# Three stage borders of a four-stage kernel: who spreads, who loads, and what goes first

**Profile.** How to read it: one execution, slowest core, us unless ns; L and a number is a source line. 1 busy time by engine, 2 the same in 40 slices (tenths; PEclk the granted TensorE clock), 3 DMA queues, 4 the chain that set the end, 5 groups by cost and what they waited for, 6 DMA issues and landing times. The chain is left out here.

```text
span 4358.0 us, 106169 instructions
## 1 busy us (share of the span) xinstructions
PE 3810.0 (87%) x39573; PEld 2687.7 (62%) x39573; DVE 3596.5 (83%) x7969; ACT 2798.6 (64%) x5651; POOL 2885.4 (66%) x2913
## 2 busy tenths in 40 slices
PE   1002699999999999999999999999999998889998
PEld 1001377765777667775677756777477775667776
DVE  8989599988999889997999979999799986653334
ACT  2001588866888678885788858887588874543334
POOL 5955599966999479993999929998399970000000
PEclk7555799999999999999999999999999998989999
DMA  0010111111111111111111111111011110000000
GB/s 22 0 38 20 56 37 40 41 56 30 41 41 38 49 35 41 41 41 41 44 37 41 41 41 45 41 41 61 20 41 41 41 31 22 1 6 10 10 10 24
DMA packets 82229, 147.40 MB, mean 34 GB/s; under 512 B 30618, under 2 KB 54356, under 8 KB 79828
## 3 DMA queue, kind: packets, MB, share of 16 engines
q1 hardware_dynamic: 81748, 140.97, 11.0%
HBM read 33.91 MB, written 6.29 MB: 9 GB/s over the span
## 5 line engine op out<-in xcount | busy, mean ns | idle before, releaser
L794 POOL TENSOR_TENSOR b_qk<-b_qk,b_m 128x512 f32<-128x512 f32 x768 | 973.9, 1277 | 328.6 <-DVE b_m L1410 319.3
L801 POOL TENSOR_TENSOR b_qk<-b_qk,b_rn 128x512 f32<-128x512 f32 x768 | 776.6, 1042 | 79.4 <-DVE b_rn L1432 69.3
L887 PE MATMUL b_PQ<-b_wqkv,b_xst 128*128 128x512 f32 x1536 | 791.7, 598 | 37.8 <-POOL b_xst L789 23.6
L1407 DVE TENSOR_TENSOR b_qk<-b_PQ,b_tab 128x512 f32<-128x512 f32 x768 | 529.1, 689 | 111.9 <-ACT b_sq L1173 96.2
L1209 ACT COPY b_PTz<-b_PT 64x512 f32<-64x512 f32 x768 | 443.8, 578 | 239.4 <-PE b_PT L929 234.7
L1173 ACT ACTIVATE b_sq<-b_PQ 128x512 f32<-128x512 f32 x768 | 459.9, 599 | 175.0 <-DVE b_ss L1415 117.5
L905 PEld LDWEIGHTS b_PT<-identf,b_qk 128*128 128x128 f32 x3072 | 370.3, 141 | 318.8 <-issue 293.5
L1410 DVE TENSOR_TENSOR b_m<-b_PQ,b_tab 128x512 f32<-128x512 f32 x768 | 523.1, 681 | 0.0
L1415 DVE TENSOR_REDUCE b_ss<-b_sq 128x8 f32<-128x512 f32 x768 | 503.4, 676 | 0.0
L905 PE MATMUL b_PT<-identf,b_qk 128*128 128x128 f32 x3072 | 472.8, 277 | 3.8 <-ACT b_qTz L1181 2.2
L1181 ACT COPY b_qTz<-b_PT 64x512 f32<-64x512 f32 x768 | 441.2, 574 | 16.2 <-PE b_PT L905 11.5
(11 more groups left out here) (284 smaller groups left out, 7229.8 us busy)
## 6 DMA issues: line engine op xcount, KB each, us to landing
b_VS<-b_V SPq DMA_DIRECT2D x192, 384.0 KB, 3.5
b_VS<-b_V SPq DMA_DIRECT2D x192, 128.0 KB, 3.4
b_wqkv<-in_L_ffn_Wqkv_dram SPq DMA_DIRECT2D x6, 1536.0 KB, 8.3
b_tab<-in_rot_dram SPq DMA_DIRECT2D x6, 1024.0 KB, 8.5
d_w<-in_L_ffn_W_dram SPq DMA_DIRECT2D x32, 128.0 KB, 2.1
b_wo<-in_L_ffn_Wo_dram SPq DMA_DIRECT2D x6, 512.0 KB, 4.1
a_X<-in_L_attn_x_dram SPq DMA_DIRECT2D x1, 2048.0 KB, 7.9
x<-a_V SPq DMA_DIRECT2D x1, 2048.0 KB, 6.3
```

Source lines behind the costliest of these rows:

```text
L794: pool.tensor_tensor(x, x, m2[:, c % 2, :], ALU.add).then_inc(summed, 1)
L801: pool.tensor_tensor(x, x, rn[:, j % 2, 8 * c:8 * c + 8].unsqueeze(2).broadcast_to([P, 8, DH]), ALU.mult)\
L887: pe.matmul(PQ[c % 2][:, :], xst[:, j % 2, :], wqkv[:, c * 512:(c + 1) * 512], start=True, stop=True)\
L1407: dve.tensor_tensor(qk[:, j % 2, c * 512:(c + 1) * 512].rearrange("p (h d) -> p h d", d=DH), src, ctab, ALU.mult)
```

**Old kernel.**

| what | value |
|---|---|
| time, median of 3 runs | 4348.81 us (4348.29 to 4357.59) |
| profiled execution, its time / its span | 4360.05 / 4358.0 us |
| busy: PE, DVE, ACT, POOL | 3810.0, 3596.5, 2798.6, 2885.4 us |
| last spread of stage A ends | 455.46 us |
| layer 0: issue of wqkv / of the table / the scale loads all issued | 456.12 / 456.60 / 461.49 us |
| first statistics of stage C start | 3654.94 us |
| maxima of the second image start | 3733.87 us |

**Reference program.**

```python
# A: delta-rule scan over time, 16 heads of 8
rk = l2norm(h per head); wk = rk one step earlier; v = h @ Wv.T
S = S + wk (v - wk S) * beta;  o = (rk S) * gate;  f = o @ Wo.T
# B: 6 layers
for i in range(6):
    x = local_attention(shift_tokens(x) @ Wqkv[i], window 32,
            q, k: l2norm, times q_scale / k_scale, rotary with scale) @ Wo[i] + x
    x = geglu_ffn(layernorm(shift_tokens(x)) * ln_g + ln_b) + x
# C: causal attention, one head of 128
a = softmax(tril(q k^T / sqrt(128)));  f = a @ v
# D: 16 experts, the best 3 of a softmax gate, relu MLPs 128 -> 256 -> 128
```

**Patch.** At the end of A, ScalarE spreads the first five groups and VectorE the last three, and each of the eight groups has a bank of its own (`LAST`), so that TensorE no longer waits for a spread. In B, the scale loads of layer 0 are issued by ScalarE's queue, the mask's load comes after the table's, and in the head of layer 0 VectorE multiplies the table, so that GpSimd stages the columns without it; layers 1 to 5 keep SyncE and GpSimd. In C, the second layer norm's seeds come behind the copies of V, its `end` behind the first block's maxima, and the third's `begin`, seeds and `end` go into the loop over blocks.

```diff
+        LAST = PT + [PV[0], PV[1]] + [ZP[:, k * BANK:(k + 1) * BANK] for k in range(4)]
+        DVE_SPREAD = 5
+        def spread(g):
+            x = LAST[g][:, :].rearrange("p (u b c) -> p u b c", u=4, b=B)
+            for a in range(2):
+                r = slice(HALF * a, HALF * a + HALF)
+                yield XA[r, :, a:a + T].rearrange("p b (c l) -> p l b c", l=L)[:, 4 * g:4 * g + 4], x[r]
...
                 pe.wait_ge(xn1_ready, g + 1)
-                if g >= 2:
-                    pe.wait_ge(xa_ready, g - 1)
-                turn(xn, g, g)
+                if g == 0:
+                    pe.wait_ge(v_ready, 3 * NG)
+                    pe.wait_ge(ph_dve, L + 1)
+                turn(xn, g, LAST[g])
...
-            for g in range(NG):
+            for g in range(DVE_SPREAD):
                 act.wait_ge(turned, 2 * NG + g + 1)
...
+                for dst, src in spread(g):
+                    act.copy(dst, src)
...
+            for g in range(DVE_SPREAD, NG):
+                dve.wait_ge(turned, 2 * NG + g + 1)
+                for dst, src in spread(g):
+                    dve.tensor_copy(dst, src)
...
+        def load_scales(eng, l):
...
                 sp.dma_start(tab[:, :, :, :], rot_dram).then_inc(tab_in, 16)
...
+                if l > 0:
+                    load_scales(sp, l)
...
+            load_layer(0)
             sp.dma_start(mask[:, :, :], mask_dram).then_inc(mask_in, 16)
-            load_layer(0)
...
             def head(l):   # GpSimd
...
+                if l > 0:
+                    pool.wait_ge(tab_in, value(pool, (l + 1) * (16 * 9)))
+                    pool.tensor_tensor(tab[:, :, :, :], tab[:, :, :, :],
+                                       svec[:, :, :].unsqueeze(1).broadcast_to([P, NJ, 4, DH]), ALU.mult).then_inc(tab_ready, 1)
...
         def _(act):
+            load_scales(act, 0)
...
             def head(l, g8):   # VectorE
...
+                if l == 0:
+                    dve.wait_ge(tab_in, 16 * 9)
+                    dve.tensor_tensor(tab[:, :, :, :], tab[:, :, :, :],
+                                      svec[:, :, :].unsqueeze(1).broadcast_to([P, NJ, 4, DH]), ALU.mult).then_inc(tab_ready, 1)
...
-                    if k < len(beside):
-                        seeds(beside[k])
+                    if k == 0 and beside:
+                        seeds(beside[0])
...   # the copies of V
-                for n in beside[2:]:
+                for n in beside[1:2]:
                     seeds(n)
...   # in ScalarE's loop over blocks
+                    if i == 3:
+                        for n in beside[2:]:
+                            seeds(n)
...   # VectorE
-                for n in BESIDE[b]:
+                first, second, third = BESIDE[b][0:1], BESIDE[b][1:2], BESIDE[b][2:3]
+                for n in first:
                     begin(n)
                     end(n)
+                for n in second:
+                    begin(n)
...
                 maxima(b, 0)
+                for n in second:
+                    end(n)
                 maxima(b, 1)
                 for i in range(NJ):
                     block_of(b, i)
+                    for n in third:
+                        if i == 1:
+                            begin(n)
+                        elif i == 2:
+                            end(n)
```

More of the change, by code:

```diff
@@ L186, in stage_a @@
         terms_ready = sem("a_terms_ready")
-        bv_ready, scanned, o_dve, o_pool, x1_ready, xn1_ready, xa_ready = (
+        bv_ready, scanned, o_dve, o_pool, x1_ready, xn1_ready = (
             sem("a_bv_ready"), sem("a_scanned"), sem("a_o_dve"), sem("a_o_pool"), sem("a_x1_ready"),
-            sem("a_xn1_ready"), sem("a_xa_ready"))
+            sem("a_xn1_ready"))
         block = ctx.enter_context(nc.Block())
@@ L354, in _, with turn @@
             pe.wait_ge(wT_ready, 1)
-            def turn(src, g, k):
+            def turn(src, g, bank):
                 for u in range(4):
-                    ins = pe.transpose(PT[k % 2][:, u * P:(u + 1) * P], src[:, 4 * g + u, :], identf[:, :])
+                    ins = pe.transpose(bank[:, u * P:(u + 1) * P], src[:, 4 * g + u, :], identf[:, :])
                 ins.then_inc(turned, 1)
@@ L376, in _ @@
                     pe.wait_ge(xT_ready, g - 1)
-                turn(xn, g, g)
+                turn(xn, g, PT[g % 2])
                 if g >= 1:
@@ L385, in _ @@
                     pe.wait_ge(xT_ready, NG + g - 1)
-                turn(O, g, g)
+                turn(O, g, PT[g % 2])
                 pe.wait_ge(xT_ready, NG + g + 1)
@@ L695, in there @@
             return (j >= 0 or not first) and (j < NJ or not last)
+        def load_scales(eng, l):
+            at = lambda w: w[bass.ds(l, 1)]
+            for t, (src, lo) in enumerate([(q_scale, 0), (q_scale, 1), (k_scale, 0), (k_scale, 1)]):
+                for a in range(2):
+                    f = (a + lo) % 2
+                    eng.dma_start(svec[:, t, a * DH // 2:(a + 1) * DH // 2],
+                                  at(src)[0, f * DH // 2:(f + 1) * DH // 2].partition_broadcast(P)).then_inc(tab_in, 16)
         @block.sync
@@ L852, in head @@
                 n8 = counts(pool, l * NBLK, 1, 2, 4)
-                pool.wait_ge(tab_in, value(pool, (l + 1) * (16 * 9)))
-                pool.tensor_tensor(tab[:, :, :, :], tab[:, :, :, :],
-                                   svec[:, :, :].unsqueeze(1).broadcast_to([P, NJ, 4, DH]), ALU.mult).then_inc(tab_ready, 1)
+                if l > 0:
+                    pool.wait_ge(tab_in, value(pool, (l + 1) * (16 * 9)))
+                    pool.tensor_tensor(tab[:, :, :, :], tab[:, :, :, :],
+                                       svec[:, :, :].unsqueeze(1).broadcast_to([P, NJ, 4, DH]), ALU.mult).then_inc(tab_ready, 1)
                 stage(n8, 0, l, 0, True)
```

**Estimate beforehand.** Three borders (end of A, start of B, stage C) were taken to bind serially, so time taken from their chains carries to the end. 5 + 10 + 8 = 23 us off gave 4326 us, from 4319 to 4336.

**Outcome.** New time over old: 0.9952, so close to no change.

The changed kernel took 4334.0 us as the median of 6 runs (4326.26 to 4338.92), the kernel before 4355.16 us beside it (6 runs, 4348.29 to 4360.46). The ratio is 0.9952 with a 95% interval of 0.9938 to 0.9966: faster by 21 us, at least 15 and at most 27. The profiled execution of the changed kernel took 4330.74 us, its span is 4328.8 us.

What follows compares the result with a forecast made beforehand.

Steps and rivals of the forecast that it cites:

- End of A: End of stage A: with five groups left ScalarE ends near 449.2 us, VectorE's halves at 448.4 to 451.4; 5 us off.
- Start of B: Head of stage B: scales on another queue, product on VectorE at about 466.5 us, first chunk at 468.8, 10 us earlier.
- scales that land no sooner: Fallback for B's head: if the scales land no sooner, the shorter product and early columns still give 5.5 us.
- The forecast's 2.2 us for the product: B's table product on VectorE: some 2.2 us long, estimated from 0.69 us for a quarter as many elements.
- Images of C: Stage C: values first gives about 2 us in each of three images; the first image gains 5, returns 3; together 8.
- The reason given for these three images: Stage C, second image: ScalarE copies V's first half at 3731.83 us behind second seeds, though ready at 3729.25; values first gains 2.
- The way to a slower kernel: Scale packets delay weights and table by 20 us at B's start, third seeds stall C's blocks: about 4358 us; slower 0.02.

**Why the prediction was right, and where its terms were off.**

The forecast was 4326 us (4319 to 4336), 23 us off the 4348.8 us of three runs. Measured: 4334.0 against 4355.2 us, 21 us off. The main cause is that three chains, one behind the other, each got shorter: by about 4.7 us at the end of A, 5.5 us at the first chunk of B and 10.9 us in the images of C, 21.1 together.

That these add up to the 21 measured does not prove the split. B as a whole, from its start to ScalarE's table load at C's front, took 3195.4 us before and 3183.2 to 3188.1 us in the six kernels that kept its changed head, which is more than 5.5 us; and with A, the product and C put back one at a time the kernel took 5.8, 9.9 (a single run) and 13.0 us longer, 28.7 together. The surplus is not accounted for. Stages whose code is the same everywhere vary too: the time from D's table load to the end was 524.9 to 530.1 us.

The total was met partly by luck: B's first chunk gained 4.5 us less than forecast and C's images 2.9 us more. Of the 8 us by which 4334.0 lies above 4326, 6 come from the base, since the three runs were that much faster than the later median.

- **End of A: 5 us forecast, 4.7 measured.** VectorE took the last three groups in 6.16 us and the spreads ended at 450.76 instead of 455.46. With A alone put back, B started 4.5 us later and the kernel took 4339.8 us, 5.8 more than with the whole change. As forecast.
- **Start of B: 10 us forecast, 5.5 measured at the first chunk.** VectorE's first chunk of q and k waits for the table times the scales, so for the eight small scale loads. The step that failed is that the scales, once on ScalarE's queue, would let the product start near 466.5 us on the old time axis, 10.8 us into the stage. It started 15.50 us into the stage, as before (15.56), again released by the last scale load; that it began at 466.54 us is only A's shift. With the scales put back on SyncE's queue the product started at 15.03 us, so the queue is worth nothing here. The scales shared the transfer engines with bulk loads issued sooner: with the output and feed-forward weights held until the scales had landed, the product started at 13.03 us. The Trainium skill says in "DMA: Bandwidth & Descriptors", section "Issuing engines are not separate DMA queues", that issuing from several engines saves only the sequencer's time; this case's 15.03 against 15.50 us agrees. What did bring the 5.5 us is what the forecast named for scales that land no sooner, to the tenth: 2.29 us on VectorE in place of 4.49 on GpSimd, and columns, projection and squares done ahead. (The forecast's 2.2 us for the product does not follow from the row it names: four times 0.69 is 2.8.) With the product put back on GpSimd the first chunk came 23.10 us into the stage again. By the first logarithm of the seeds for the norms of q and k the head had gained 6.9 us (33.59 instead of 40.49 us into the stage). The other 1.4 us go with TensorE's clock in the projections that follow the first chunk: several took 1.06 us each before where the changed kernel ran them at 0.59. A kernel with the changed B, altered only in stage C, lost them too (35.05 us), so they are not steadily the change's.
- **Images of C: 8 us forecast, 10.9 measured.** The four images, from the first copy of q to stage D's table load, took 144.4 and 145.4 us with the order of before (in two kernels) and 132.3 to 137.2, 134.0 on average, with the changed order (in five). With C alone put back the kernel took 4347.0 us, 13 more than with the whole change. For the first image the forecast had 5 us off ahead of the first exp and 3 returned by the third layer norm in the loop, numbers that it worked out from no row; both came out, 12.8 to 7.6 us up to the first exp and 26.3 to 29.7 us behind it. The mis-sized term is images two to four: 2 us each, 6 together, where the three took 105.4 us before, 96.6 in the changed kernel and 95.5 in four others with its order, 9 to 10 us less. The third alone gave 3.6 (36.09 to 32.52 us).
- **The reason given for these three images was half of it.** The forecast put their gain down to V's copy going ahead of the second seeds. With that kept, but the second layer norm's roots ahead of the first maxima, the third image took 35.37 us and images two to four 104.9: no gain to speak of. In the second image before, VectorE had finished the roots only 1.27 us ahead of the maxima (the end of the last root at 3732.60, the maxima at 3733.87; 2.39 us in the third image, where the clock was lower), so V's copy alone could bring the maxima forward by no more than that. Nor could the roots' place alone help, by the same profile: those maxima waited for the scores and not for the roots. No run moved the roots with V's copy left late. So the two moves pay together: one brings the scores sooner, the other lets VectorE take them at once.
- **What the forecast left out is TensorE's clock.** In images two to four before, TensorE waited 3.20 us inside V's projection for that copy, and the granted clock from q's copy to the first exp was 0.83 to 0.95. Where it was still 0.95 there, in the second image, it was 0.68 in the blocks behind it (3734.72 to 3744.00 us). In the changed kernel the wait is 0.73 us and the clock up to the first exp 1.00 (2.4 GHz). With V early but the roots first, TensorE waited 2.73 us for the first exp instead, and the clock fell to 0.64 and 0.81 in the blocks behind it. So a third image whose first exp came 1.76 us later ended 2.85 us later, some 1.1 us more. The changed kernel's own second image shows the same price: up to its first exp it equals the third, but its next blocks ran at 0.82 instead of 1.00, and it took 33.63 instead of 32.52 us.
- **The way to a slower kernel did not come up.** The scale packets delayed the table's landing from 8.2 to 9.8 us after its issue, not by 20, and nothing waited for the table.

The profiles overstate the gain: their spans differ by 29.2 us. The front of C, from ScalarE's table load to the first copy of q, has the same code in all kernels. It took 28.5 us in the profile after, at a granted clock of 1.00 in its first 10 us, and 34.3 to 35.6 in the seven other profiles, at 0.53 to 0.61. Six of these seven keep most of the change, so the 7 us are most likely chance; one trace of the changed kernel does not show it.

**What to carry to other kernels.**

When a start-up waits for many small loads, do not count on a second queue while bulk transfers are issued beside it: here it brought nothing, holding the weights back brought the product 2.5 us forward, and shortening what follows the landing brought 5.5. Before moving one operation ahead, look how far behind the next chain into the same consumer ends: here it was 1.27 us, and moving the one operation without the other gave nothing. Compare two profiles stretch by stretch, and take a difference where no code differs as the noise of the rest.

**What was not expected of the hardware.**

In these kernels a wait of about 3 us on TensorE was followed by a lower granted clock, so that it cost more than itself. In all nine images two to four with a wait of 3.20 or 2.73 us (the kernel before, the one with C put back, the one with the roots first) the clock was 0.64 to 0.90 either up to the first exp or in the 9 us behind it. With waits of 0.73 and 0.96 us both stretches ran at 1.00 in 14 of 15 images; the exception is the 33.63 us image at 0.82, so the short waits do not make it certain. A stretch of 9 us at 0.81 or 0.82 cost some 1.1 us.

A copy of 64 x 512 elements out of PSUM with the strided writes into XA costs 1.03 us on VectorE and 1.04 on ScalarE, more than the 0.58 us of ScalarE's contiguous copy of twice the partitions.
